# Bias by one split-weight pass, normalisation on VectorE, nine pairs weighed by ScalarE and added by GpSimd, in a new order

## The diff under test

The weighing of nine of the 32 pairs (`SCALED`: five in the first layer, four in the second) leaves VectorE: ScalarE weighs the outputs out of the O bank in four instructions (`wa`), GpSimd adds the two halves (`fold`) and adds them to the residual (`join`), which `xb` then takes up. All twelve normalisations go from ScalarE to VectorE, and `shift` falls away. GpSimd splits `comb` into a high and a low part (`cs`), one transpose turns both tiles, and one fp32r matmul of 48 filled rows against a block matrix of b2 (split once at the start) makes the bias of 256 tokens. TensorE's idle products at the start are spread over the first waits. The second tile of the last `down` goes to the bank AT, so that its sums can start after the first tile. AT is also freed earlier for `r`, and the list has a new order. The removed branches that no unit used are left out here.

```diff
+S_RING = 3
...
-WARM_UP = 9
-KEEP_WARM = 5
...
+BUSY = {'ident': 9, 'x': 2, 'stats': 1, 'moments': 5, 'rstd': 2, 'turn': 3}
...
-NORM_ON_ACT = [('0', 0), ('0', 1), ('0', 2), ('0', 3), ('1', 0), ('1', 1), ('1', 2), ('1', 3), ('L', 0), ('L', 1), ('L', 2), ('L', 3)]
...
+SCALED = (((), (0,), (0, 1), (0, 1)), ((0, 1), (0,), (0,), ()))
+
+NORM_ON_ACT = []
...
 ORDER = """
-stat0.0 mom0.0 rstd0.0 gatew.0 vectors.0 norm0.0 yT0.0 stat0.1 hi0.0 mom0.1 w1hi.0 lo0.0 rstd0.1 w1hi.1 w1lo.0
...
+zero.1 zero.0 stat0.0 mom0.0 rstd0.0 vectors.0 norm0.0 w1hi.0 yT0.0 w1lo.0 hi0.0 lo0.0 up.0 gatew.0 w1hi.1 score0.0
...
+        def out_bank(j, c):
+
+            return AT if j == LAST and c else o_bank(j)
...
+        def o_emptied(j):
+            if scaled(j):
+                return scaled_made, nth("wa", j)
+            return sum_step[split(j)[0]], sums(j) + PAIR * TILES
...
+            def split_weights(f):
+                def step(u):
+                    parts = comb_split[f][:, u, 0:SPLITS * TILES * E].rearrange("p (s c e) -> p s c e", s=SPLITS, c=TILES)
+                    pool.wait_ge(split_zeroed, nth("zero", f))
+                    pool.wait_ge(comb_made[f], nth(f"comb{f}", u))
+                    nc.gpsimd.tensor_copy(parts[:, 0:SPLITS:2], comb[f][:, here(u), 0:E].unsqueeze(1).to_broadcast([P, 2, TILES, E])).then_inc(comb_hi_made[f], 1)
+                    pool.wait_ge(comb_hi_made[f], nth(f"cs{f}", u))
+                    nc.gpsimd.tensor_tensor(parts[:, 1], comb[f][:, here(u), 0:E], parts[:, 0].bitcast(F32), ALU.subtract).then_inc(comb_lo_made[f], 1)
+                return step
...
+            def fold_pair(j):
+                n = s_uses.index(j)
+                pool.wait_ge(scaled_made, nth("wa", j))
+                nc.gpsimd.tensor_tensor(fold[:, n % S_RING], S[:, n % S_RING, 0:UNIT], S[:, n % S_RING, UNIT:2 * UNIT],
+                                        ALU.add).then_inc(fold_made, 1)
...
+            def join_pair(j):
                 f, u, p = split(j)
+                n = joined(f, u).index(j)
+                pool.wait_ge(fold_made, nth("fold", j))
+                if n:
+                    pool.wait_ge(join_made, nth("join", joined(f, u)[n - 1]))
+                elif f == 0:
+                    pool.wait_ge(x_in[u], 16)
+                else:
+                    pool.wait_ge(x2_made, nth("x2", u))
+                onto = XA[f] if n else (X0, X2)[f]
+                nc.gpsimd.tensor_tensor(flat(XA[f][:, here(u)]), flat(onto[:, here(u)]), fold[:, s_slot(j)], ALU.add).then_inc(join_made, 1)
...
+            def scale_outputs(j):
+                f, u, p = split(j)
+                n = s_uses.index(j)
+                act.wait_ge(comb_made[f], nth(f"comb{f}", u))
+                act.wait_ge(down_done, nth("down", j))
+                if n >= S_RING:
+                    act.wait_ge(fold_made, nth("fold", s_uses[n - S_RING]))
+                for k in range(PAIR):
+                    for c in range(TILES):
+                        at, e = k * UNIT + c * P, PAIR * p + k
+                        last = nc.scalar.activation(S[:, n % S_RING, at:at + P], o_bank(j)[:, at:at + P], ACT.Copy,
+                                                    scale=comb[f][:, u * TILES + c, e:e + 1])
+                last.then_inc(scaled_made, 1)
...
                 def step(u):
                     act.wait_ge(sm_full, bank_nth("SM", f"cT{f}", u))
-                    nc.scalar.activation(combT[f][:, u], SM[0:E, 0:UNIT], ACT.Copy).then_inc(combT_made[f], 1)
+                    nc.scalar.activation(combT[f][:, u], SM[:, 0:P], ACT.Copy).then_inc(combT_made[f], 1)
                 return step
...
+            def b2_low(_):
+                rows = slice((SPLITS - 1) * TILES * E, SPLITS * TILES * E)
+                dve.wait_ge(b2_hi_made, 1)
+                nc.vector.tensor_tensor(b2_split[rows], b2_f[rows], b2_split[rows].bitcast(F32), ALU.subtract).then_inc(b2_lo_made, 1)
...
             def add_bias(f, src):
                 def step(u):
+                    onto = src
+                    if joined(f, u):
+                        onto = XA[f]
+                        dve.wait_ge(join_made, nth("join", joined(f, u)[-1]))
                     dve.wait_ge(sm_full, bank_nth("SM", f"bias{f}", u))
-                    nc.vector.tensor_tensor(flat(XB[f][:, here(u)]), SM[:, 0:UNIT], flat(src[:, here(u)]), ALU.add).then_inc(xb_made[f], 1)
-                return step
-
...
             def weigh_and_sum(j):
                 f, u, p = split(j)
-                dst, made, at = (X1, OUT)[f], sum_step[f], sums(j)
-                by_tile = f == 1 and p == PAIRS - 1
-                dve.wait_ge(down_done, nth("down", j))
-                if p == 0:
+                mine = summed(f, u)
+                at = mine.index(j)
+                dst, made, done = (X1, OUT)[f], sum_step[f], sums(j)
+                by_tile = f == 1 and j == mine[-1]
+                if j == LAST:
+                    dve.wait_ge(last_tile_done, 1)
+                else:
+                    dve.wait_ge(down_done, nth("down", j))
+                if at == 0:
                     dve.wait_ge(comb_made[f], nth(f"comb{f}", u))
                     dve.wait_ge(xb_made[f], nth(f"xb{f}", u))
                 steps = [(k, c) for c in range(TILES) for k in range(PAIR)] if by_tile else [(k, c) for k in range(PAIR) for c in range(TILES)]
-                done_at = {c: sums(j - 1) + PAIR * TILES if p else 0 for c in range(TILES)}
+                done_at = {c: sums(mine[at - 1]) + PAIR * TILES if at else 0 for c in range(TILES)}
                 for n, (k, c) in enumerate(steps):
                     t, e = u * TILES + c, PAIR * p + k
+                    if j == LAST and c == 1 and k == 0:
+                        dve.wait_ge(down_done, nth("down", j))
                     if done_at[c]:
                         dve.wait_ge(made, done_at[c])
-                    first = p == 0 and k == 0
-                    nc.vector.scalar_tensor_tensor(out=dst[:, t], in0=o_bank("down", j)[:, k * UNIT + c * P:k * UNIT + (c + 1) * P],
+                    first = at == 0 and k == 0
+                    nc.vector.scalar_tensor_tensor(out=dst[:, t], in0=out_bank(j, c)[:, k * UNIT + c * P:k * UNIT + (c + 1) * P],
                                                    scalar=comb[f][:, t, e:e + 1], in1=XB[f][:, t] if first else dst[:, t],
                                                    op0=ALU.mult, op1=ALU.add).then_inc(made, 1)
-                    done_at[c] = at + n + 1
+                    done_at[c] = done + n + 1
 
...
+            def keep_busy(times):
+
+                for _ in range(times):
+                    nc.tensor.matmul(O[0][:, 0:P], ident[:], ident[:], start=True, stop=True)
 
             pe.wait_ge(ident_made, 1)
-            for _ in range(WARM_UP):
-                nc.tensor.matmul(O[0][:, 0:P], ident[:], ident[:], start=True, stop=True)
+            keep_busy(BUSY["ident"])
+            pe.wait_ge(x_in[0], 16)
+            keep_busy(BUSY["x"])
+            pe.wait_ge(stats["0"], 1)
+            keep_busy(BUSY["stats"])
+            pe.wait_ge(moments["0"], 1)
+            keep_busy(BUSY["moments"])
+            pe.wait_ge(rstd_made["0"], 1)
+            keep_busy(BUSY["rstd"])
 
...
                 def step(u):
-                    pe.wait_ge(comb_made[f], nth(f"comb{f}", u))
+                    pe.wait_ge(comb_lo_made[f], nth(f"cs{f}", u))
                     bank_free("SM", f"cT{f}", u)
-                    for c, n in enumerate(tiles(u)):
-                        last = nc.tensor.transpose(SM[0:E, c * P:(c + 1) * P], comb[f][:, n, 0:E], ident[:])
-                    last.then_inc(sm_full, 1)
-                return step
...
             def bias(f):
                 def step(u):
+                    pe.wait_ge(b2_lo_made, 1)
                     pe.wait_ge(combT_made[f], nth(f"cC{f}", u))
...
                     bank_free("SM", f"bias{f}", u)
-                    for c in range(TILES):
-                        last = nc.tensor.matmul(SM[:, c * P:(c + 1) * P], combT[f][:, u, c * P:(c + 1) * P], b2_f[:], start=True, stop=True)
-                    last.then_inc(sm_full, 1)
+                    nc.tensor.matmul(SM[:, 0:UNIT], combT[f][:, u], b2_split[:].rearrange("k c d -> k (c d)"),
+                                     start=True, stop=True).then_inc(sm_full, 1)
                 return step
 
...
             def down(j):
                 f, u, p = split(j)
                 pe.wait_ge(w2_in, 16)
-                pe.wait_ge(*hidden_done(j))
...
-                else:
-                    output_bank_free("down", j)
-                    for c in range(TILES):
-                        for k in range(PAIR):
-                            at = k * UNIT + c * P
-                            last = nc.tensor.matmul(o_bank("down", j)[:, at:at + P], h_slot(j)[:, at:at + P], w2_f[:, PAIR * p + k],
-                                                    start=True, stop=True)
```

(186 more changed lines are left out.)

96 lines of the change are left out of this document (40 added, 56 removed).

## What the kernel has to compute

```python
x = x + 0.5 * ffn(layernorm(x));  x = x + attn(layernorm(x));  x = x + 0.5 * ffn(layernorm(x))

def ffn(x, gate_w, gate_b, w1, b1, w2, b2):          # 8 experts, top 2 by score
    scores = x @ gate_w + gate_b
    topk_s, topk_i = top_k(scores, 2)
    comb = zeros_like(scores).at[arange(n)[:, None], topk_i].add(topk_s)
    h = maximum(einsum('nd,edh->neh', x, w1) + b1, 0)
    eo = einsum('neh,ehd->ned', h, w2) + b2
    return einsum('ne,ned->nd', comb, eo)

def attn(x, ...):
    key, value, rec = token-shift mixes of x;  r = sigmoid(rec) @ Wr.T;  k = key @ Wk.T;  v = value @ Wv.T
    step: q = max(u + k_t, w); a = exp(-w - q) a + exp(u + k_t - q) v_t; b = exp(-w - q) b + exp(u + k_t - q); out a / b
    return (wkv * r) @ Wo.T + bo
```

## Baseline

| what | value |
|---|---|
| time, median of 3 runs | 99.47 us (99.29 to 100.06) |
| the profiled execution | 99.3 us, span of its slowest core 97.5 us |
| spans of the eight cores | 95.4 to 97.5 us |
| busy share of the span | PE 88%, PEld 80%, DVE 79%, ACT 54%, POOL 28% |
| busy time | PE 85.9, DVE 77.3, ACT 52.4, POOL 27.7 us |

### Profiler output for the unedited kernel

How to read it: one execution, slowest core, us unless ns; L and a number is a source line. 1 busy time by engine, 2 the same in 40 slices (tenths; PEclk the granted TensorE clock), 3 DMA queues, 4 the chain that set the end, 5 groups by cost and what they waited for, 6 DMA issues and landing times. The chain is left out here.

```text
span 97.5 us, 2044 instructions; the slowest of 8 cores (95.4 to 97.5 us)
## 1 busy us (share of the span) xinstructions
PE 85.9 (88%) x622; PEld 77.9 (80%) x622; DVE 77.3 (79%) x309; ACT 52.4 (54%) x134; POOL 27.7 (28%) x74
## 2 busy tenths in 40 slices
PE   3936899997998999999899968899979999999950
PEld 3935789996997989979799846899849997997840
DVE  0405664987799997999999999699989595797981
ACT  6034596844435999466559835248666445361300
POOL 5142457004320544025523285230603050000000
PEclk9999999999999999999999997599995799999999
DMA  1489300000000000000000000001000001000001
GB/s 49 116 137 370 116 0 0 0 10 0 0 0 0 3 7 0 0 0 3 3 7 0 0 0 0 0 0 55 5 0 0 3 0 54 0 7 27 27 0 54
DMA packets 3130, 2.57 MB, mean 26 GB/s; under 512 B 296, under 2 KB 2736, under 8 KB 3120
## 3 DMA queue, kind: packets, MB, share of 16 engines
q1 hardware_dynamic: 2704, 2.23, 7.7%
q10 hardware_dynamic: 416, 0.21, 1.2%
HBM read 1.92 MB, written 0.52 MB: 25 GB/s over the span
## 5 line engine op out<-in xcount | busy, mean ns | idle before, releaser
L891 PE MATMUL O<-w_f,H 128*128 128x128 f32 x256 | 35.4, 286 | 1.2 <-DVE X L696 1.0
L522 ACT ACTIVATE H<-Z,pack 128x256 f32<-128x256 f32 x64 | 26.0, 470 | 18.9 <-PE Z L850 18.8
L891 PEld LDWEIGHTS O<-w_f,H 128*128 128x128 f32 x256 | 32.1, 198 | 3.4 <-issue 2.6
L846 PE MATMUL Z<-y_hi,w_hi 128*128 128x256 f32 x64 | 20.4, 319 | 0.8 <-ACT y_hi L507 0.6
L850 PE MATMUL Z<-y_lo,w_hi 128*128 128x256 f32 x64 | 18.7, 292 | 0.0
L847 PE MATMUL Z<-y_hi,w_lo 128*128 128x256 f32 x64 | 18.5, 290 | 0.0
L696 DVE SCALAR_TENSOR_TENSOR OUT<-O,comb,OUT 128x128 f32<-128x128 f32 x56 | 16.5, 342 | 0.8
L696 DVE SCALAR_TENSOR_TENSOR X<-O,comb,X 128x128 f32<-128x128 f32 x56 | 15.7, 340 | 0.7 <-PE O L891 0.5
L846 PEld LDWEIGHTS Z<-y_hi,w_hi 128*128 128x128 f32 x64 | 12.6, 197 | 1.7 <-ACT y_hi L507 0.8
L850 PEld LDWEIGHTS Z<-y_lo,w_hi 128*128 128x128 f32 x64 | 12.6, 197 | 0.2 <-DVE y_lo L617 0.2
L847 PEld LDWEIGHTS Z<-y_hi,w_lo 128*128 128x128 f32 x64 | 12.7, 198 | 0.0
(11 more groups left out here) (83 smaller groups left out, 129.2 us busy)
## 6 DMA issues: line engine op xcount, KB each, us to landing
w_f<-w SPq DMA_DIRECT2D x1, 512.0 KB, 7.7
out<-OUT SPq DMA_DIRECT2D x8, 64.0 KB, 1.5
X<-x SPq DMA_DIRECT2D x3, 128.0 KB, 6.2
w_f<-w SPq DMA_DIRECT2D x2, 128.0 KB, 4.7
w_f<-w SPq DMA_DIRECT2D x1, 256.0 KB, 6.6
att_T<-att_w SPq DMA_DIRECT2D x1, 256.0 KB, 6.4
X<-x ACTq DMA_DIRECT2D x1, 128.0 KB, 6.7
pack<-packed ACTq DMA_DIRECT2D x1, 78.5 KB, 2.8
```

What stands on the lines that cost most here:

```text
L522: last = nc.scalar.activation(h_slot(j)[:, toks(k)], z_bank(j)[:, toks(k)], ACT.Relu, bias=b1_col[:, e:e + 1])
L846: nc.tensor.matmul(z, w1_hi[:, e], y_hi[f][:, toks(u)], start=True, stop=False)
L891: last = nc.tensor.matmul(o_bank("down", j)[:, at:at + P], h_slot(j)[:, at:at + P], w2_f[:, PAIR * p + k], start=True, stop=True)
```

## On the chip

The kernel now needs 5.4% less time.

The changed kernel takes 94.20 us (median of 4 runs, 94.12 to 94.43) against 99.59 us before (4 runs, 99.29 to 100.06): ratio 0.946, 95% interval 0.942 to 0.950, 5.4 us off.

A forecast was written before the change was run, and what follows sets the result against it. VectorE (30 to 50 us) and TensorE (lowered clock, 60 to 80 us) set the time. Bias 1.0 + 1.6, clock 1.6, last bank 0.4, less routing weights 0.4: 4.2 us off 99.47, so 95.2 us, between 92.6 and 98.2.

The forecast's parts named there:

- a bias that takes less of TensorE: TensorE's chain of waits: 0.52 us less per unit; 1.0 us for the final two, 1.6 for half the other six.
- the shorter normalisation path: Normalisations: no shift, and 0.4 us in place of two 0.485 us ScalarE instructions; no gain of its own in the sum.
- VectorE loses a net 7 us: VectorE, mostly the crowded middle: 12.2 us of weighings go, 5.1 us of normalising come; TensorE then idles less.
- The clock: TensorE at 0.84 for 20 us cost some 3.2 us; half, 1.6 us, counted back as TensorE idles less.
- The routing weights' way through GpSimd: Routing weights pass GpSimd on their way to the bias: a cost of 0.4 us where it shows.
- The last output split over two banks: End of the kernel: splitting the last output bank saves about 0.4 us of sums.
- The other side: ScalarE's weighings, 1.9 us before relus, hold TensorE while GpSimd's additions hold `xb`: 101 us; chance of slower 0.10.

## Looking back

### Why the prediction was right in its sum, and where its steps were not

The time was forecast at 95.2 us, 4.2 off, and came out at 94.2, 5.4 off. The direction, the range and the size hold; two steps of the sum do not. That the sum came near is in part luck: its largest term, 2.6 us for a bias that takes less of TensorE, gains 0.3 us by itself on undisturbed cores (granted clock 0.99 or more throughout), and the shorter normalisation path, worth more, stood in it without a price.

The main cause is VectorE's stream, as work and waits together: VectorE works as long as before (77.1 and 77.4 us) and idles 4.1 us less (18.3 and 14.2). The table takes an undisturbed core of each kernel; idle is span less VectorE's busy time, in us. The times 98.75 and 93.71 are from another chip, on which the kernel before took 97.62 us (2 executions).

| kernel | time | span | VectorE busy | idle |
|---|---|---|---|---|
| before | 99.59 | 95.4 | 77.1 | 18.3 |
| before, new bias alone | 98.75 | 95.0 | 77.9 | 17.1 |
| before, new bias, normalisations on VectorE, new start and end | 99.65 | 97.2 | 83.6 | 13.6 |
| the same, nine pairs' sums left out | 93.71 | 91.0 | 74.8 | 16.2 |
| changed | 94.20 | 91.6 | 77.4 | 14.2 |
| changed, old bias | 100.13 | 95.4 | 78.8 | 16.6 |
| changed, normalisations on ScalarE | 99.08 | 96.3 | 71.0 | 25.3 |

The new bias, the normalisations and the changed start and end take 4.7 us of idle time from VectorE and put 6.5 us of work on it: nothing gained by themselves. Leaving nine pairs of sums out gives 6.2 us back, with the output banks that those sums held. With both, the same busy time fits into a span shorter by 3.8 us. Of the 4.1 us of idle time saved, 1.9 lie in the first 16 us (9.5 before, 7.6 after, 9.3 with the normalisations back on ScalarE): there the normalisations fill time in which VectorE had waited.

- **"VectorE loses a net 7 us."** This step failed. Its busy time went from 77.1 to 77.4 us. I took 36 sums at their recorded 0.34 us, 12.2; back to back a pair takes 1.14, so 10.3 for nine. I took 24 normalising instructions at 0.21 us, from the only tensor-scalar instruction of that size, which multiplies by a constant; with a mean and a factor read per row they recorded 0.34 (median) and are 8.0 us busy, not 5.1. Splitting b2 (0.4 us) and a difference (0.6) and a quotient (0.5) of one unit, which came over from GpSimd, add 1.5, and two instructions stretched beside GpSimd's (last section) 1.0; that closes to 0.2 beside the measured 0.3, though in the old order leaving the nine pairs' sums out took only 8.8 off. What fell was idle time.
- **The bias: 0.52 us for each of eight units, 2.6 us of the 4.2 counted.** Mis-sized, and it was not a term of its own. The new product holds the chain for 0.28 us, not 0.12: the 0.12 was the step from one product to the next in a dense row, where one product's own record is 0.32, and the bias addition waits for the end of a single one. In the kernel before, the new bias alone gained 0.3 us on undisturbed cores and nothing in the time (98.75 beside 97.62 us on that chip): VectorE's wait for the bias fell from 3.5 to 0.9 us, and its wait for the high part of the normalised tokens, which ScalarE makes, rose from 1.7 to 3.4. Put back the old way in the changed kernel, the bias cost 5.9 us, 4.05 of them on undisturbed cores, about half a microsecond for nearly every unit. Counting two biases whole and half of the other six is right for neither.
- **The shorter normalisation path, named without a price.** It was a large term: back on ScalarE the kernel took 99.08 us, 4.9 more, though VectorE had 6.4 us less to do. VectorE's wait for the high part that ScalarE makes went from 3.4 to 7.6 us. How much of this is the path, how much ScalarE's longer queue, is not shown.
- **The clock: 1.6 us back, half of 3.2.** Right in size, not in its working: the dips of the slowest core are gone whole, and that gave 1.4 us, not 3.2. The slowest core stood 2.2 us above the undisturbed ones before and 0.8 after. The cause that I gave, less work on VectorE that lets TensorE idle less, is not shown: VectorE's work did not shrink, with the old bias the dips came back (50 of 80 cores), with the normalisations on ScalarE they hardly did (2 of 80).
- **The routing weights' way through GpSimd, charged 0.4 us.** TensorE's waits in the changed kernel hold none for it; with the new bias and the normalisations in the old order, all pairs on VectorE, they hold 2.1 us.
- **The last output split over two banks, 0.4 us.** Not tried by itself.
- **The other side, ScalarE's weighings in front of the relus (101 us).** It did not come. A weighing took 0.379 us, not 0.485, TensorE waited 0.4 us for them in all, and VectorE's bias addition waited for no addition of GpSimd. The Trainium skill, "ScalarE: Activation LUTs", under "What ACT_TABLE_LOAD costs", has 186 ns and 0.833 ns per element, with some 93 ns for each operand read per row; for 128 elements that is an estimate of 386 ns with one such operand and 479 with two. The trace agrees: 379 ns for the weighing with its one, 485 for the old normalisation with its two.

The Trainium skill, "Perfetto Trace Analysis", under "Identifying the Most-Contended Engine", advises to optimize the engine with the highest occupancy first. Read as busy time alone, that would speak against the normalisations on VectorE, which was among the busiest (81% of the span on an undisturbed core, TensorE 89%); here the kernel is 4.9 us slower without them there.

Left open: how the new order shares its part with ScalarE's route. With the pairs back on VectorE and five products moved behind the bias the kernel took 116.02 us, but in that run the order no longer fits the work.

### What to carry to other kernels

When two engines are near their limits, a part of a change need not have a price of its own: the new bias was worth 0.3 us on an undisturbed core before VectorE was relieved and 4 us after. Price an engine as busy time plus idle time, and ask of each move which of the two it changes; moving short work onto a busy engine can pay if it takes out a round trip through two others, provided that work without such a round trip leaves it. Take sums of many small instructions from the time between their starts in a dense stretch, not from the recorded length of one, and the price of an instruction from one with the same kinds of operands.

### What was not expected of the hardware

A VectorE instruction that reads two tensors from SBUF can be stretched where a GpSimd instruction runs: in these lines the one that starts second is. On the undisturbed core of 91.6 us the same mixing instruction took 0.95 us beside a GpSimd addition and 0.47 elsewhere. The timeline of VectorE there (start, us, what):

```profile
39.02 0.47 DVE L717 SCALAR_TENSOR_TENSOR mixed_v<-diff,pack,yT 128x256 f32<-128x256 f32 x1
39.42 0.95 DVE L717 SCALAR_TENSOR_TENSOR mixed_k<-diff,pack,yT 128x256 f32<-128x256 f32 x1
40.29 0.47 DVE L717 SCALAR_TENSOR_TENSOR mixed_r<-diff,pack,yT 128x256 f32<-128x256 f32 x1
```

And GpSimd's, on the same core:

```profile
39.28 0.80 POOL L445 TENSOR_TENSOR XA<-X,fold 128x256 f32<-128x256 f32 x1
40.37 0.98 POOL L431 TENSOR_TENSOR fold<-S 128x256 f32<-128x256 f32 x1 [0.28 <-ACT S L496]
```

The second mixing instruction started 0.14 us after GpSimd's addition and took twice its time. The third started 0.08 us before GpSimd's `fold` and took its usual 0.47; the `fold` took 0.98 us in place of 0.72.

A scan at 56.36 us took 1.22 in place of 0.74 us beside a `fold` that ran from 56.24 to 57.04. The Trainium skill, "SBUF — State Buffer", under "Who interferes with whom", says that a VectorE instruction with two SBUF inputs contends with a GpSimd instruction that reads SBUF; the trace agrees. It cost the relieved VectorE about 1 us in these two. Two pairs of normalising instructions, which read one tensor and two per-row factors, were stretched too: 0.97 and 1.01 us beside a GpSimd product and a `fold`, where the others took 0.57 to 0.60.
